# Three partial diagonal tiles of the softmax denominators, added by GpSimd instead of TensorE

**Profiler page.** One profiled execution on the slowest core, in us unless ns is written; L12 is line 12 of the kernel. 1 busy time (PEld: TensorE's weight loads), 2 busy tenths in 40 slices (PEclk: granted clock), 3 DMA queues, 4 the chain that ended last, 5 costly groups with the idle time before them and its releaser, 6 DMA issues. The chain is left out here.

```text
span 2920.0 us, 42983 instructions
## 1 busy us (share of the span) xinstructions
PE 2830.9 (97%) x15944; PEld 1669.4 (57%) x15944; DVE 1871.1 (64%) x3483; ACT 1522.3 (52%) x2904; POOL 1427.7 (49%) x657
## 2 busy tenths in 40 slices
PE   8989999999999999999999999999898999999996
PEld 7877555554555554555554555553486566556653
DVE  4467888885778775778775778870463544444544
ACT  3232456666566666566667566666424434444332
POOL 0000266778566778566778566778671201111110
PEclk9998899999999999999999999999999999999998
DMA  6558456668746678746668746667694100111000
GB/s 241 189 192 250 120 142 148 148 152 187 181 131 151 157 159 190 183 129 154 154 157 191 172 128 142 142 160 190 172 331 137 58 15 30 44 44 44 30 29 15
DMA packets 138711, 407.95 MB, mean 140 GB/s; under 512 B 11632, under 2 KB 28528, under 8 KB 111888
## 3 DMA queue, kind: packets, MB, share of 16 engines
q0 software_dynamic: 32272, 226.77, 33.0%
q1 hardware_dynamic: 101056, 169.07, 20.1%
q10 hardware_dynamic: 5184, 9.44, 1.0%
HBM read 114.33 MB, written 70.78 MB: 63 GB/s over the span
## 5 line engine op out<-in xcount | busy, mean ns | idle before, releaser
L1046 ACT ACTIVATE pT<-s_bank 128x512 f32<-128x512 f32 (+5 forms) x2176 | 1086.7, 578 | 647.9 <-PE s_bank L1215 470.5
L1063 DVE TENSOR_REDUCE row_max<-m_bank 128x1 f32<-128x512 f32 (+4 forms) x2240 | 1254.1, 624 | 265.5 <-PE m_bank L1168 173.0
L986 POOL TENSOR_TENSOR part_sum<-part_sum,pT 128x2048 f32<-128x2048 f32 x192 | 889.0, 4630 | 121.2 <-ACT pT L1046 116.7
L1215 PE MATMUL s_bank<-q_sb,k_sb 104*128 104x512 f32 (+3 forms) x2176 | 839.1, 411 | 11.6 <-ACT pT L1046 7.6
L1168 PE MATMUL m_bank<-k_sb,q_sb 96*128 96x512 f32 (+4 forms) x2240 | 843.0, 410 | 7.5 <-POOL max_terms L958 2.5
L1168 PEld LDWEIGHTS m_bank<-k_sb,q_sb 96*128 96x128 f32 x2240 | 432.4, 196 | 204.8 <-DVE row_max L1063 126.5
L1215 PEld LDWEIGHTS s_bank<-q_sb,k_sb 104*128 104x128 f32 x2176 | 410.3, 192 | 208.2 <-ACT pT L1046 122.5
L1232 PE MATMUL o_bank<-pT,v_sb 128*32 128x512 f32 (+5 forms) x4352 | 499.0, 576 | 0.0
L986 POOL TENSOR_TENSOR part_sum<-pT 128x2048 f32<-128x2048 f32 x28 | 127.7, 4560 | 304.6 <-ACT pT L1046 156.8
L1232 PEld LDWEIGHTS o_bank<-pT,v_sb 128*32 128x32 f32 (+1 forms) x4352 | 113.4, 110 | 229.9 <-ACT pT L1046 115.2
L1641 POOL TENSOR_TENSOR f_var_eps<-f_mean_var,eps 128x4 f32<-128x4 f32 x8 | 1.6, 202 | 473.8 <-DVE f_mean_var L1860 473.8
(11 more groups left out here) (198 smaller groups left out, 3423.7 us busy)
## 6 DMA issues: line engine op xcount, KB each, us to landing
moved_sum<-pT POOLq DMA_DIRECT2D x208, 1024.0 KB, 7.4
q_sb<-qT_hi SPq DMA_DIRECT2D x64, 256.0 KB, 5.0
k_sb<-kT_hi SPq DMA_DIRECT2D x48, 256.0 KB, 8.3
x_in<-in_x SPq DMA_DIRECT2D x8, 1024.0 KB, 6.1
qT_hi<-q_hi SPq DMA_DIRECT2D x8, 1024.0 KB, 4.2
qT_lo<-q_lo SPq DMA_DIRECT2D x8, 1024.0 KB, 6.5
q_sb<-qT_lo SPq DMA_DIRECT2D x32, 256.0 KB, 4.7
aT<-o_sb ACTq DMA_DIRECT2D x32, 256.0 KB, 5.1
```

The costliest lines, as they stand in the source:

```text
L986: pool.tensor_tensor(total, pT[:, slot(S - 1), :, q0:] if j and kt == 1 else total, pT[:, slot(S), :, q0:], ALU.add).then_inc(pool_added, 1)
L1046: act.activation(pT[0:rows, slot(S), h, q0:], s_bank[(HG * S + h) % S_RING][0:rows, q0:], ACT.Exp, scale=SCALE).then_inc(exp_done, 1)
L1063: dve.tensor_reduce(row_max[:, j % 2, r, h, c:c + 1], m_bank[p % M_BANKS][:, 0:n], AX_X, ALU.max).then_inc(unit_max, 1)
L1215: mm = pe.matmul(out[:, q0:], k_sb[0:R_END, h, at:at + P], q_sb[query_buffer(g, j)][0:R_END, h, q0:], start=True, stop=kt < 4 * j)
```

**Timings so far.**

| | before |
|---|---|
| time, median of 3 runs | 2925.99 us (2920.41 to 2928.67) |
| profiled execution: time, span | 2921.6 us, 2920.0 us |
| TensorE matmul busy | 2830.9 us (97%) |
| VectorE busy | 1871.1 us (64%) |
| ScalarE busy | 1522.3 us (52%) |
| GpSimd busy | 1427.7 us (49%) |

**Task.**

```python
scores = jnp.einsum('bhqd,bhkd->bhqk', qh, kh) * scale
mask = jnp.arange(Lkv)[None, :] <= jnp.arange(Lq)[:, None]
scores = jnp.where(mask[None, None], scores, -jnp.inf)
attn = jax.nn.softmax(scores, axis=-1)
out = jnp.einsum('bhqk,bhkd->bhqd', attn, vh)
```

**Change tried.**

`adder` no longer gives the tiles with `kt` above 4j to TensorE, except in block 0; the last key tile (2 keys) stays there. Blocks 6 and 7 have no other tiles above 4j, so they keep their division, and so does block 0. In `denominators` TensorE now sums the moved parts first, then GpSimd's, then the tiles that are left to it; its wait for GpSimd stands behind the moved parts.

```diff
 def adder(j, kt):
 
-    if kt > 4 * j or kt == KT - 1:
+    if j == 0 and kt or kt == KT - 1:
         return "matmul"
     return "transfer" if j and kt and kt % 2 == 0 and kt <= key_tiles(j) - 4 else "pool"
 
                 def denominators(p, g, j):
 
-                    reach(pe, pool_added, PO * g + PO_BEFORE[FIRST_STEP[j + 1]])
+                    bank_free(p)
+                    out = [m_bank[p % M_BANKS][h * HD:(h + 1) * HD, :] for h in range(HG)]
                     for c in range(CHAINS) if j else ():
                         reach(pe, moved[c], 16 * (TR[c] * g + TR_BEFORE[c][FIRST_STEP[j + 1]]))
-                    bank_free(p)
-                    out = [m_bank[p % M_BANKS][h * HD:(h + 1) * HD, :] for h in range(HG)]
-                    end = key_tiles(j) - 1
+                        for h in range(HG):
+                            pe.matmul(out[h], ones[:, :], moved_sum[:, c, h], start=c == 0, stop=False)
+                    direct = [kt for kt in range(key_tiles(j)) if adder(j, kt) == "matmul"]
+                    reach(pe, pool_added, PO * g + PO_BEFORE[FIRST_STEP[j + 1]])
                     for h in range(HG):
-                        pe.matmul(out[h], ones[:, :], part_sum[:, j % 2, h], start=True, stop=False)
-                    for c in range(CHAINS) if j else ():
+                        mm = pe.matmul(out[h], ones[:, :], part_sum[:, j % 2, h], start=j == 0, stop=not direct)
+                    for kt in direct:
+                        q0, rows = first_query(j, kt), key_rows(kt)
                         for h in range(HG):
-                            pe.matmul(out[h], ones[:, :], moved_sum[:, c, h], start=False, stop=False)
-                    for kt in range(end + 1):
-                        if adder(j, kt) == "matmul":
-                            q0, rows = first_query(j, kt), key_rows(kt)
-                            for h in range(HG):
-                                mm = pe.matmul(out[h][:, q0:], ones[0:rows, :], pT[0:rows, slot(ST * g + FIRST_STEP[j] + kt), h, q0:],
-                                               start=False, stop=kt == end)
+                            mm = pe.matmul(out[h][:, q0:], ones[0:rows, :], pT[0:rows, slot(ST * g + FIRST_STEP[j] + kt), h, q0:],
+                                           start=False, stop=kt == direct[-1])
                     mm.then_inc(block_done, 1)
```

**Effect.** New time over old: 0.992, so faster.

The changed kernel took 2901.72 us (median of three runs, 2900.75 to 2903.43); a fourth run of it, 3813.31 us at a granted clock of 0.648, is left out. The kernel before took 2924.4 us beside it (four runs). The ratio is 0.992, with a 95% interval of 0.9907 to 0.9934: 0.66% to 0.93% faster, or 22.7 us by these medians.

A forecast was written before the change was run, and what follows sets the result against it. The prediction took TensorE to bound attention and counted 27 us of the 29.6 us (20 x 1.48) of removed matmuls, with GpSimd's adds hidden: 2926 - 27 = 2899 us, range 2886 to 2912.

The forecast's parts named there:

- TensorE's own time: Attention stage: TensorE, busy 498.02 of 500 us, sets the pace, so work taken out of its stream comes off the end.
- The size of a set: Diagonal-tile matmuls, query blocks 1 to 5 of four head groups: 24 instructions occupy 1.48 us a block, 29.6 us for twenty.
- The sum by busy time of each shape: Same matmuls priced from rows by form: 36.9 us for twenty blocks, not used because overlap with neighbours is counted too.
- The allowance: TensorE's order searched again at build time: 2 to 3 us either way; 27 us counted of the 29.6.
- GpSimd in time: Blocks 1 to 5: GpSimd's new adds, 6.8 us a block, 137 us in all, end before TensorE's sum begins.
- The order: All TensorE work is searched again because tiles on GpSimd release slots without waiting for the sum; 2 to 3 us either way.
- GpSimd's part last: TensorE's sum reads the moved parts first, giving GpSimd 1.9 us more before its part is needed.
- The rival: Short blocks: GpSimd falls behind, TensorE waits 3 us at each sum, 60 us against 29.6 won, about 2956 us; slower 0.05.

**Why the prediction was right.**

The forecast was 2899 us, faster; the kernel took 2901.72 us.

- **The main cause: TensorE's own time.** The forecast was that TensorE sets the pace of attention, so that matmuls taken out of it come off the end. Right. With the 12 matmuls (three tiles of four heads, 24 instructions) put back into each of the 20 blocks, and everything else of the change kept, the time was 2924.93 us, as before the change (ratio 0.9995, 0.9986 to 1.0005). In the two traces a block's sum takes 3.98 us before and 2.69 us after; 20 sums are 25.9 us shorter (79.67 to 53.77), and attention up to its last sum is 25.7 us shorter (1782.6 to 1756.9).
- **The size of a set.** The forecast took 1.48 us for the 24 instructions of a block, 29.6 us in all. This was too much by 0.19 us a block: the sum of a block became 3.98 - 2.69 = 1.29 us shorter, 25.8 us for twenty. The lines of one sum in the kernel before, with the scores behind it, show where the 0.19 us lie:

```profile
900.50 1.04 PE L1192 MATMUL m_bank<-part_sum,ones 128*32 128x512 f32 x8
...
901.36 1.90 PE L1195 MATMUL m_bank<-moved_sum,ones 128*32 128x512 f32 x16
...
903.08 1.48 PE L1200 MATMUL m_bank<-pT,ones 128*32 128x384 f32 x24
...
904.49 0.50 PE L1168 MATMUL m_bank<-k_sb,q_sb 96*128 96x512 f32 x1
```

  1.48 us runs from the set's first start to the modelled end of its last matmul, but the next matmul starts 1.41 us behind the set's first (904.49 - 903.08; the same in all 20 sums). The other 0.12 us did not go away with the set: it belongs to whatever stands last before the scores. GpSimd's part, a full tile of 512 columns, took 0.86 us with more of the sum behind it (900.50 to 901.36), and 0.98 us with the scores behind it in the kernel after (896.04 to 897.02). The pace within the sum gives the right price in advance: 384 + 256 + 128 columns are 1.5 full tiles, and 1.5 x 0.86 = 1.29 us. The sum by busy time of each shape, 36.9 us, was rightly set aside: those rows count overlap in full.
- **The allowance.** From its 29.6 us the forecast took 2.6 us for the newly searched order, without a reason for this size. The runs show no cost of the order beyond 1 to 2 us, which are within their noise. The set was 3.8 us too large, and TensorE lost time at one place of the feed-forward part (below); that the deduction brought the forecast nearer was luck.
- **GpSimd in time.** The forecast put the new adds at 6.8 us a block, 137 us in all, ended before TensorE's sum begins. They measured 3.46 + 2.38 + 1.28 us, 7.13 us a block and 142.5 us in all, and ended 2.9 to 6.5 us before the sum in all 20 blocks. With the three tiles left out of the denominators altogether, so that GpSimd had nothing to add, the kernel took 2902.76 us against 2901.72 us. Two things left room for them: GpSimd had stood idle at that place (11.62 us in the block looked at), and the sum begins 6.2 to 8.9 us behind the block's last exponential. The Trainium skill, page "GPSIMD Engine Reference", section "Elementwise — side-by-side cycle accounting", gives 4497 ns for an add of 2048 float32 elements per partition; the trace has 4565 and 4636 ns here.
- **The main work of VectorE and ScalarE was not slowed.** VectorE's row maxima of 512 columns took 680 ns before and after, ScalarE's exponentials of 512 columns 608 ns. The Trainium skill, page "SBUF — State Buffer", section "Who interferes with whom", says that a VectorE instruction with at most one input in SBUF, outside its two-port modes, does not contend with GpSimd; these maxima read PSUM, and the equal 680 ns agree.
- **The order.** The forecast allowed 2 to 3 us either way for the new search. With the order of before and all else of the change the kernel took 2899.48 us, within the interval of the changed kernel. Whether the new order costs 1 to 2 us stays open.
- **GpSimd's part last.** The forecast listed it as a reserve of 1.9 us against waiting. It was not needed: in blocks 1 to 5 of the kernel after, GpSimd's part was ready 2.9 us or more before the sum's first matmul, and in the kernel before 2.5 us or more before every sum. With that part of the change alone the kernel took 2925.08 us (ratio 1.0001).
- **The rival.** GpSimd falling behind in the short blocks, with a wait of 3 us at each sum, did not occur. The tightest of the changed blocks had 2.9 us to spare, block 1 of the third group.

Not foreseen was the rest: of the 25.7 us of attention some are given back in the feed-forward part, whose code the change does not touch. It took 716.5 us before and 723.9 us after in the profiled executions. Not all of this comes with the removed matmuls: with all of them in place and only the order within the sum changed it took 719.1 us. The waits of TensorE by line in the kernel after, from 2500 to 2600 us (total, times, longest):

```profile
PE acc L1899 <- issue: 3.0, 1, 3.0
PE ring L1921 <- ACT y L1690: 0.5, 1, 0.5
PE ring L1956 <- ACT sT L1674: 0.2, 1, 0.2
```

and in the kernel before, from 2500 to 2620 us:

```profile
PE ring L1923 <- ACT y L1692: 0.9, 2, 0.5
PE ring L1958 <- ACT sT L1676: 0.3, 2, 0.2
```

There is a stop of 3.0 us, for which no engine and no data is named, in the midst of 16 matmuls that ran through before. With the stop and what follows it these 16 matmuls took 5.0 us longer, of the 7.4.

**What to carry to other kernels.**

Where one engine is busy for 99% of a stretch, move its small chores to an engine that idles at that place, and price the gain by the pace at which matmuls of that kind start behind one another (here 1.29 us a block), not by the sum of busy times (1.85 us) nor by the length of the set in the timeline (1.48 us): what the last matmul costs on the way to other work stays with whichever is last. Check in the timeline that the new work ends before its consumer begins; an idle gap before the consumer is worth more as evidence than the average load of the engine. Then try the parts one at a time: here the removed matmuls carried the whole gain, and the new place of GpSimd's part, meant to hide a wait, had no wait to hide.

**What the runs showed of the hardware.**

The stop of TensorE in code that the change does not touch comes with the missing matmuls. Each kernel was profiled once. In the profiles of the three kernels that lack the matmuls (the changed one, the one with TensorE's order of before, the one whose three tiles are left out of the denominators) it is there, 371 us behind the first matmul of the feed-forward part, for 2.9 to 3.05 us; in the three that have them it is not. It falls behind the sixth of 16 matmuls of one line, which, by the kernel's source, are TensorE's first work after a loop jumps back for its second pass. Their starts were spread over 3.1 us in the kernels without the stop, and over 8.0 us in the changed kernel, 7.1 us with the order of before and 7.0 us with the tiles left out. The timeline and the stretches of the kernel after show more of it (start, length, instructions, of a view that begins at 2545 us, so its first line counts four of the six matmuls before the stop; then busy times, with PEclk third from the right):

```profile
2544.53 1.45 PE L1899 MATMUL acc<-sT,ws 128*64 128x512 f32 x4
...
2549.03 4.11 PE L1899 MATMUL acc<-sT,ws 128*64 128x512 f32 x10 [3.05 <-issue]
```

```profile
2540.00:2550.00 10.00, 6.95 (x29) 4.38 (x29) 7.59 (x16) 0.00 (x0) 1.23 (x2) 1.00 0.33 108
2550.00:2554.00 4.00, 4.00 (x11) 1.42 (x8) 0.00 (x0) 0.81 (x2) 0.00 (x0) 0.57 0.02 4
2554.00:2560.00 6.00, 6.00 (x29) 4.33 (x27) 4.52 (x7) 1.75 (x3) 0.00 (x0) 1.00 0.00 0
```

TensorE stood still for 3.05 us, and the granted clock, which had been full (2.4 GHz), had a mean of 0.57 in the 4 us from 2550 us, so it was at the lower level (1.2 GHz) for most of them; then it was full again. In the two other kernels with the stop the clock stayed full behind it (1.00), so the lower clock does not always follow it. The profile names no semaphore for the stop, and an instruction packet of 16,384 bytes begins 2.3 us before it ends. The Trainium skill, page "Runtime: NRT & Kernel Launch", section "Instruction fetch mechanics", says that instructions are fetched in blocks of 16 KiB and that a taken branch outside the fetched pages stalls until its page has come. The trace shows such packets of 16,384 bytes, but one also lies among these 16 matmuls in the three kernels without a stop. That the shorter instruction stream moves a block's boundary to a bad place so that the jump back has to wait for it, is a guess, and moving it by other means was not tried; the cause of the stop stays open.
